# Cross-attention keys projected transposed and kept as float32, with 64-row float32 scores

**Profiler page.** How to read it: one execution, slowest core, us unless ns; L and a number is a source line. 1 busy time by engine, 2 the same in 40 slices (tenths; PEclk the granted TensorE clock), 3 DMA queues, 4 the chain that set the end, 5 groups by cost and what they waited for, 6 DMA issues and landing times. The chain is left out here.

```text
span 1390.0 us, 18492 instructions; the slowest of 8 cores (1370.0 to 1390.0 us)
## 1 busy us (share of the span) xinstructions
PE 1212.5 (87%) x6715; PEld 805.7 (58%) x6715; DVE 969.5 (70%) x1836; ACT 461.4 (33%) x724; POOL 512.0 (37%) x457
## 2 busy tenths in 40 slices
PE   6999999999989997998798999966888777878747
PEld 5576675675666775656575656733555453347622
DVE  6777586586686887657866546976878772768841
ACT  3242232232222232222132212214988891731011
POOL 2444343343344443323333333313656651051200
PEclk9899999899999998999899999988999997986769
DMA  9799997979848657514489995889999978985000
GB/s 264 214 242 229 242 237 231 241 215 253 198 107 247 127 133 209 128 46 107 106 282 250 245 293 128 226 177 281 322 323 323 324 250 269 331 262 173 1 5 4
DMA packets 186377, 286.53 MB, mean 206 GB/s; under 512 B 16360, under 2 KB 117352, under 8 KB 186160
## 3 DMA queue, kind: packets, MB, share of 16 engines
q1 hardware_dynamic: 165264, 232.48, 62.5%
q10 hardware_dynamic: 21024, 52.88, 11.8%
HBM read 219.62 MB, written 65.71 MB: 205 GB/s over the span
## 5 line engine op out<-in xcount | busy, mean ns | idle before, releaser
L347 PE MATMUL banks<-kv_w_hi,kv_ctxT_hi 128*128 128x512 f32 x808 | 346.9, 429 | 27.0 <-POOL kv_ctxT_lo L410 14.5
L347 PE MATMUL banks<-kv_w_hi,kv_ctxT_lo 128*128 128x512 f32 x808 | 327.7, 406 | 0.0
L347 PE MATMUL banks<-kv_w_lo,kv_ctxT_hi 128*128 128x512 f32 x808 | 327.2, 405 | 0.0
L425 POOL TENSOR_TENSOR kv_kn<-kv_kn,kv_ks 128x512 f32<-128x512 f32 (+1 forms) x101 | 106.0, 1049 | 377.0 <-DVE kv_kn L475 377.0
L347 PEld LDWEIGHTS banks<-kv_w_hi,kv_ctxT_hi 128*128 128x128 f32 x808 | 159.4, 197 | 94.3 <-issue 49.8
L403 ACT CAST kv_k<-kv_r 128x512 bf16<-128x512 f32 (+1 forms) x101 | 62.1, 615 | 384.1 <-DVE kv_r L483 384.1
L410 POOL TENSOR_TENSOR kv_ctxT_lo<-kv_ctxT,kv_ctxT_hi 128x512 fp32r<-128x512 f32 (+1 forms) x101 | 130.8, 1295 | 156.0 <-ACT kv_ctxT_hi L379 156.0
L347 PEld LDWEIGHTS banks<-kv_w_hi,kv_ctxT_lo 128*128 128x128 f32 x808 | 159.0, 197 | 36.5
L347 PEld LDWEIGHTS banks<-kv_w_lo,kv_ctxT_hi 128*128 128x128 f32 x808 | 160.1, 198 | 29.0 <-issue 1.0
L467 DVE TENSOR_TENSOR kv_kn<-banks,kv_bias 128x512 f32<-128x512 f32 (+1 forms) x101 | 69.4, 687 | 116.6 <-PE banks L347 116.3
L430 POOL TENSOR_TENSOR kv_k<-kv_r,kv_k 128x512 bf16<-128x512 f32 (+1 forms) x101 | 117.2, 1160 | 25.4 <-ACT kv_k L403 25.4
(11 more groups left out here) (400 smaller groups left out, 1854.8 us busy)
## 6 DMA issues: line engine op xcount, KB each, us to landing
kv_ctxT<-ctxT SPq DMA_DIRECT2D x50, 512.0 KB, 11.9
v_d<-kv_values SPq DMA_DIRECT2D x25, 1024.0 KB, 6.7
kA_d<-kv_k SPq DMA_DIRECT2D x50, 512.0 KB, 9.4
common<-ctxT SPq DMA_DIRECT2D x24, 1024.0 KB, 15.2
common<-ctx ACTq DMA_DIRECT2D x48, 512.0 KB
common<-kA_d SPq DMA_DIRECT2D x44, 512.0 KB, 13.2
ca_values<-v_d ACTq DMA_DIRECT2D x24, 544.0 KB, 8.7
kB_d<-kv_k SPq DMA_DIRECT2D x25, 512.0 KB, 11.6
```

The costliest lines, as they stand in the source:

```text
L347: last = self.env.nc.tensor.matmul(bank, a[:, c, :], b[:, c, f], start=c == 0 and m == 0, stop=c == ND - 1 and m == 2)
L425: nc.gpsimd.tensor_tensor(heads, heads, repeat(self.ks[j % 2][0:n, 0, :].rearrange("p (h a) -> p h a", a=1), 2, HD), ALU.mult).then_inc(se ...
```

**Timings so far.**

- device time, median of 3 (lowest to highest): 1377.6 us (1377.12 to 1378.9)
- span of the profiled execution, slowest core: 1390.0 us
- cores, span: 1370.0 to 1390.0 us
- PE busy: 1212.5 us (87%)
- DVE busy: 969.5 us (70%)
- POOL busy: 512.0 us (37%)
- ACT busy: 461.4 us (33%)
- HBM read, written: 219.62 MB, 65.71 MB

**Task.**

```python
def _fq_sym(x, axis):
    s = jnp.maximum(jnp.max(jnp.abs(x), axis=axis, keepdims=True) / 127.0, 1e-08)
    return jnp.clip(jnp.round(x / s), -127.0, 127.0) * s

q = (x @ Wq + bq).reshape(1, B * N, H, hd)               # hd = 32, H = 16
kv = (cond @ Wkv + bkv).reshape(1, -1, 2, H, hd)         # 12808 keys, 512 -> 1024
k, v = kv[:, :, 0], kv[:, :, 1]
q, k, v = _fq_sym(q * scale, -1), _fq_sym(k, -1), _fq_sym(v, over the keys)
attn = softmax(einsum('bhqd,bhkd->bhqk', q, k))
attn = _fq_unsigned(attn, axis=-1)                       # 255 steps a row
out = einsum('bhqk,bhkd->bhqd', attn, v) @ Wp + bp
```

**Change tried.**

- **Projection.** Values are projected as before, one tile an event. Keys are projected transposed, with the weights as the stationary operand and 512 context rows (a group of four tiles) as the moving one: one block of 128 key channels an event, again 12 matmuls of 512 columns. The four transposes of an event go. The high and low context tiles are held for two groups of four tiles in place of three tiles.
- **Rounding.** ScalarE takes the block out of PSUM with its bias; VectorE finds the scales over 32 channels with a transposing reduce, spreads the scale and its inverse with two 32x32 transposes and multiplies; ScalarE adds and subtracts the rounding constant in two operations; GpSimd multiplies back.
- **Store.** The keys stay float32, 4 bytes an element, in a layout by pair of heads, range and half of range; each block is stored by two DMAs of 64 partitions. The three planes go.
- **Scores.** A range of keys of one pair lies with its even groups of 512 keys on partitions 0 to 63 and its odd groups on 64 to 127. For 1024 keys there are two float32 matmuls of 64 rows, one for each half of the partitions and into a bank each, in place of four bfloat16 ones of 128 rows. The queries are transposed in float32.
- Early scores (those taken before the stage) are made in chunks of 1024 rather than 512, over four events rather than two, and there are 105 events rather than 103; the weights of the values are loaded first.

```diff
-        self.kA_d = nc.dram_tensor("kA_d", [D, 2, KEYS], BF16, kind="Internal").ap()
-        self.kB_d = nc.dram_tensor("kB_d", [D * KEYS], BF16, kind="Internal").ap()
+        self.k_d = nc.dram_tensor("k_d", [NP, -(-KEYS // (4 * BANK)), 2, 2 * HD, 2 * BANK], F32, kind="Internal").ap()
...
-    LAG, AHEAD = 2, 2
+    AHEAD = 2
     FIRST = 3
-    EVENTS = KT + LAG
-    SPLITS, RAW = 3, 3
+    EVENTS = KT + 4
+    RAW = 3
+    KB = 6
+    BLOCK_AT, LAST_AT = (0, 1, 2, 3), (0, 0, 1, 2)
...
-        self.c_hi, self.c_lo = ([sb(f"ctxT_{n}{i}", [P, ND, P], F32R) for i in range(self.SPLITS)] for n in ("hi", "lo"))
-        self.w_hi, self.w_lo, self.bkv = sb("w_hi", [P, ND, 2 * D], F32R), sb("w_lo", [P, ND, 2 * D], F32R), sb("bias", [P, 2 * D])
-        self.k3 = sb("k3", [P, 2, 3, ND, GT * P], BF16)
-        self.kn = [sb(f"kn{i}", [P, D]) for i in range(3)]
-        self.ks = [sb(f"ks{i}", [P, 2, H]) for i in range(2)]
-        self.r1 = sb("r1", [P, ND, P])
+        self.c_hi, self.c_lo = ([sb(f"ctxT_{n}{i}", [P, ND, GT * P], F32R) for i in range(2)] for n in ("hi", "lo"))
...
+        self.kb = [sb(f"keys{i}", [P, GT * P]) for i in range(self.KB)]
+        self.ks = [sb(f"ks{i}", [P, 2, GT * P // HD]) for i in range(2)]
+        self.over_inv, self.over_scale = sb("over_inv", [P, GT * P]), [sb(f"over_scale{i}", [P, GT * P]) for i in range(2)]
...
+        self.blocks = [[] for _ in range(self.EVENTS + 2)]
+        for g in range(self.GROUPS):
+            for b in range(ND):
+                at = self.BLOCK_AT if g < self.GROUPS - 1 else self.LAST_AT
+                self.blocks[self.group(g)[-1] + at[b]].append((g, b))
+        self.place = {block: i for i, block in enumerate(block for at in self.blocks for block in at)}
...
-        t = j - self.LAG
-        if t >= 0 and t == self.group(t // GT)[-1]:
-            g = t // GT
-            sp.wait_ge(self.lo_ready, t + 1)
-            k0, w = g * GT * P, self.width(g)
-            third, at = plane_three(self.env, k0)
-            for a in range(3):
-                dst = self.env.kA_d[:, a, k0:k0 + w] if a < 2 else third[:, at:at + w]
-                sp.dma_start(dst.rearrange("(g p) k -> p g k", p=P), self.k3[:, g % 2, a, :, 0:w]).then_inc(self.k_stored[g % 2], 16)
-
-    def tiles_stored(self, j):
-
-        return min(sum(self.group(g)[-1] < j - self.LAG for g in range(self.GROUPS)) * self.GT, KT)
-
-    def keys_stored(self, eng, tiles):
-
-        groups = -(-tiles // self.GT)
-        for i in range(2):
-            eng.wait_ge(self.k_stored[i], 48 * len(range(i, groups, 2)))
+        for i, g, b in self.blocks_at(j - 2):
+            sp.wait_ge(self.kd_ready, i + 1)
+            w, r, half, at = self.width(g), g // 4, g % 2, g % 4 // 2 * BANK
+            for n in range(2):
+                sp.dma_start(self.env.k_d[2 * b + n, r, half, :, at:at + w],
+                             self.kb[i % self.KB][n * 2 * HD:(n + 1) * 2 * HD, 0:w]).then_inc(self.k_stored[i % self.KB], 16)
...
-    def project(self, j, bank, side):
-
-        hi, lo, f = self.c_hi[j % self.SPLITS], self.c_lo[j % self.SPLITS], slice(side * D, (side + 1) * D)
+    def project_values(self, j):
+
+        g, cols = j // self.GT, self.in_group(j)
+        hi, lo, bank = self.c_hi[g % 2], self.c_lo[g % 2], self.vbank[j % 2]
         for c in range(ND):
             for m, (a, b) in enumerate(((hi, self.w_hi), (hi, self.w_lo), (lo, self.w_hi))):
                 if j == 0 and m == 0:
-                    self.env.nc.tensor.wait_ge((self.wk_ready, self.wv_ready)[side], c + 1)
-                last = self.env.nc.tensor.matmul(bank, a[:, c, :], b[:, c, f], start=c == 0 and m == 0, stop=c == ND - 1 and m == 2)
+                    self.env.nc.tensor.wait_ge(self.wv_ready, c + 1)
+                last = self.env.nc.tensor.matmul(bank[0:self.rows(j), :], a[:, c, cols], b[:, c, D:2 * D], start=c == 0 and m == 0, stop=c == ND - 1 and m == 2)
         return last
 
+    def project_keys(self, i, g, b):
+
+        hi, lo, w = self.c_hi[g % 2], self.c_lo[g % 2], self.padded(g)
+        for c in range(ND):
+            for m, (a, x) in enumerate(((self.w_hi, hi), (self.w_lo, hi), (self.w_hi, lo))):
+                if i == 0 and m == 0:
+                    self.env.nc.tensor.wait_ge(self.wk_ready, c + 1)
+                last = self.env.nc.tensor.matmul(self.kbank[i % 2][:, 0:w], a[:, c, b * P:(b + 1) * P], x[:, c, 0:w], start=c == 0 and m == 0, stop=c == ND - 1 and m == 2)
+        return last
+
     def tensor(self, pe, j):
-        nc, ident = self.env.nc, self.env.ident
         if j < KT:
             pe.wait_ge(self.lo_made, j + 1)
             if j >= 2:
-                pe.wait_ge(self.k_used, j - 1)
-            self.project(j, self.kbank[j % 2], 0).then_inc(self.k_full, 1)
-        t = j - self.LAG
-        if t >= 0:
-            pe.wait_ge(self.kd_ready, t + 1)
-            if t >= 1:
-                pe.wait_ge(self.r1_ready, t)
-            n = self.rows(t)
-            for g in range(ND):
-                last = nc.tensor.transpose(self.kTbank[:, g * P:g * P + n], self.kn[t % 3][0:n, g * P:(g + 1) * P], ident[0:n, 0:n])
-            last.then_inc(self.kT_full, 1)
-        if j < KT:
-            if j >= 2:
                 pe.wait_ge(self.v_ready, j - 1)
-            self.project(j, self.vbank[j % 2], 1).then_inc(self.v_full, 1)
+            self.project_values(j).then_inc(self.v_full, 1)
+        for i, g, b in self.blocks_at(j):
+            if i >= 2:
+                pe.wait_ge(self.k_out, i - 1)
+            self.project_keys(i, g, b).then_inc(self.k_full, 1)
...
     def scalar_split(self, act, t):
-        g = t // self.LG
-        act.wait_ge(self.raw_loaded[g % self.RAW], 16 * (g // self.RAW + 1))
-        if t >= self.SPLITS:
-            act.wait_ge(self.v_full, t - self.SPLITS + 1)
-        n = self.rows(t)
-        self.env.nc.scalar.copy(self.c_hi[t % self.SPLITS][:, :, 0:n], self.raw[g % self.RAW][:, :, self.in_load(t)]).then_inc(self.hi_made, 1)
+        n, g, k = t // self.LG, t // self.GT, self.rows(t)
+        act.wait_ge(self.raw_loaded[n % self.RAW], 16 * (n // self.RAW + 1))
+        if t % self.GT == 0 and g >= 2:
+            act.wait_ge(self.k_full, self.place[(g - 2, ND - 1)] + 1)
+        self.env.nc.scalar.copy(self.c_hi[g % 2][:, :, self.in_group(t)], self.raw[n % self.RAW][:, :, self.in_load(t)]).then_inc(self.hi_made, 1)
...
     def scalar(self, act, j):
         nc = self.env.nc
+        for i, g, b in self.blocks_at(j):
+            if i == 0:
+                act.wait_ge(self.bias_loaded, 16 * (1 + ND))
+            act.wait_ge(self.k_full, i + 1)
+            if i >= self.KB:
+                act.wait_ge(self.k_stored[i % self.KB], 32 * (i // self.KB))
+            nc.scalar.activation(self.kb[i % self.KB][:, 0:self.padded(g)], self.kbank[i % 2][:, 0:self.padded(g)], ACT.Identity,
+                                 bias=self.bk[:, b:b + 1]).then_inc(self.k_out, 1)
         if self.FIRST <= j + self.AHEAD < KT:
             self.scalar_split(act, j + self.AHEAD)
-        t = j - self.LAG
-        if t >= 0:
-            g, n = t // self.GT, self.rows(t)
-            if t % self.GT == 0 and g >= 2:
-                act.wait_ge(self.k_stored[g % 2], 48 * (g // 2))
-            act.wait_ge(self.kT_full, t + 1)
-            src = self.kTbank.rearrange("p (g k) -> p g k", g=ND)[:, :, 0:n]
-            nc.scalar.copy(self.k3[:, g % 2, 0, :, self.in_group(t)], src).then_inc(self.hi_ready, 1)
-            act.wait_ge(self.r1_ready, t + 1)
-            nc.scalar.copy(self.k3[:, g % 2, 1, :, self.in_group(t)], self.r1[:, :, 0:n]).then_inc(self.mid_ready, 1)
+        for i, g, b in self.blocks_at(j - 1):
+            kb = self.kb[i % self.KB][:, 0:self.padded(g)]
+            act.wait_ge(self.kn_ready, i + 1)
+            nc.scalar.activation(kb, kb, ACT.Copy, bias=MAGIC).then_inc(self.k_rounded, 1)
+            act.wait_ge(self.k_rounded, 2 * i + 1)
+            nc.scalar.activation(kb, kb, ACT.Copy, bias=-MAGIC).then_inc(self.k_rounded, 1)
...
-            n = self.rows(j)
-            heads = self.kn[j % 3][0:n, :].rearrange("p (h d) -> p h d", h=H)
-            pool.wait_ge(self.kn_ready, j + 1)
-            nc.gpsimd.tensor_tensor(heads, heads, repeat(self.ks[j % 2][0:n, 0, :].rearrange("p (h a) -> p h a", a=1), 2, HD), ALU.mult).then_inc(self.kd_ready, 1)
-        t = j - self.LAG
-        if t >= 0:
-            g, n = t // self.GT, self.rows(t)
-            pool.wait_ge(self.mid_ready, t + 1)
-            nc.gpsimd.tensor_tensor(self.k3[:, g % 2, 2, :, self.in_group(t)], self.r1[:, :, 0:n], self.k3[:, g % 2, 1, :, self.in_group(t)],
-                                    ALU.subtract).then_inc(self.lo_ready, 1)
+        for i, g, b in self.blocks_at(j - 1):
+            w = self.padded(g)
+            pool.wait_ge(self.k_rounded, 2 * (i + 1))
```

(126 more changed lines are left out.)

90 lines of the change are left out of this document (45 added, 45 removed).

**After the run.** New time over old: 0.957, so faster.

The changed kernel is faster: 1320.9, 1315.7 and 1323.2 us against 1377.1 to 1389.0 us before; the ratio is 0.957 (95% interval 0.952 to 0.962), 60 us less. Three more of its executions, the profiled one among them, are left out of this comparison, since one die ran at a clearly lower granted clock in them and they took 1362.7 to 1428.2 us. The traces are read on core 3, which has nearly the same clock in both (0.931 before, 0.944 after).

A forecast was written before the change was run, and what follows sets the result against it. TensorE was taken to bound the first stage and the DMA engines the cross-attention stage. 1377.6 - 45 - 20 gave about 1313 us, put at 1318 us as both terms may be partly taken back; range 1285 to 1350 us.

The forecast's parts named there:

- The first term: First stage, up to 935 us: removing the 404 key transposes and part of the waiting before them saves 45 us.
- the second: Cross-attention stage: keys shrink from 6 to 4 bytes an element, and the stage gives 20 us.
- The step on the transposes' own time: First stage: of 63.3 us busy in transposes, partly overlapping the neighbouring matmuls, about 35 us go.
- The step on the waits: First stage: 10 of the 24 us of waiting before the transposes go; other dependencies and the new hand-over leave some.
- the longer hand-over of a key block: Projection events: it stalls them and takes back the first stage's gain; part of the slower case, about 1395 us.
- The step on the cross-attention stage: Cross-attention: DMA engines are full; 13.1 MB fewer key bytes are worth 40 us, VectorE and ScalarE allow some 30, forecast 20.
- The step that a chunk's scores would cost as before: Cross-attention: with both array halves working at once, float32 scores cost a chunk about 0.85 us as before; thought likely.
- the slower side that the prediction warned of: Cross-attention: two 64-row matmuls run one after the other, 1.6 us a chunk, 70 us more TensorE work; slower had chance 0.07.

The follow-up runs named there:

- scores of one pass: Changed kernel with score matmuls on the upper 16 bits of the same float32 words, as bfloat16; the cross-attention stage took 176.1 us, 2.9 us less.

**Why the prediction was right, and where its terms were off.**

**The outcome.** The forecast was 1318 us (1285 to 1350), and the kernel took 1315.7 to 1323.2 us, 60 us less than before (ratio 0.957). On core 3 the gain was 70 us: 56 us up to the start of the cross-attention stage, where 45 were forecast, and 16 us in it, where 20 were. That the sum came so close is partly luck. The first term was too small and the second too large, and in each of the three executions the slowest core, at a granted clock of 0.92 to 0.93, took 16 to 23 us longer than the fastest one, at 0.94.

**The main cause is that TensorE no longer transposes keys in the projection events, and no longer waits for them.** TensorE sets the pace there. An event got 0.71 us shorter in the mean at full granted clock, and the kernel before with nothing but the transposes and their two waits left out got 0.70 us shorter, while it still stored 6 bytes a key element and did all of the old rounding and splitting on VectorE and GpSimd. The new projection has as many matmuls as the old one, but delivers the keys with their channels on the partitions.

**The step on the transposes' own time was right.** I counted 35 us for it. With the transposes left out of the kernel before and their waits kept, 97 events took 30 us less (851.5 to 821.6 us at granted clocks of 0.964 and 0.968). With four transposes put back into 93 events of the changed kernel, they took 32 us more (860.0 us, against 827.8 us for the same projection without them). A group of four costs 0.49 us in most events, and less or nothing where TensorE would have waited anyway.

**The step on the waits was mis-sized.** The profile puts 24 us of idle time in front of the transposes, and I took 10 of them, since other dependencies would leave some. They left little: with the transposes already gone, the changed kernel without the waits took 21 us less over 97 events than the kernel before with them (814.5 to 793.1 us at granted clocks of 0.975 and 0.976; it also differs in the rest of the change), and at full clock the waits were worth 0.29 us an event in the mean, 28 us over 97. So the row of the profile was about right and the discount was wrong. The waits are not spread evenly: most events lose nothing by them and a few lose up to 5 us.

**The new order of the projection took nothing back.** I feared that the longer hand-over of a key block would. On core 3 the last values' projection ended 65.7 us earlier and the first transposed attention weights came only 55.8 us earlier, which looks like 9.9 us lost. But the changed kernel had put off work: it began its fourth event 7.8 us earlier with no keys projected, and had key blocks to do until 844.7 us, behind the last values at 828.3 us, 48 short matmuls for a last group of 8 keys among them.

**The step on the cross-attention stage held: fewer bytes are what it gained from.** I argued that the DMA engines (share 0.98) bound the stage, that VectorE and ScalarE at 84% would stop the gain at about 30 us, and put 20 us. It gave 15.6 us, 194.6 to 179.0 us. The kernel before, with the loads of the third plane left out and everything else as it was, took 177.6 us for the stage (17.0 us less), so the bytes account for all of the gain. The stop came sooner than I took it: with the loads alone left out VectorE and ScalarE stood at 93 and 94% after a gain of 17 us, and in the changed kernel it was TensorE that stopped it.

**The step that a chunk's scores would cost as before was mis-sized, and with it what bounds the stage.** The two halves of the array do work at once: a chunk's scores take 1.06 us as two float32 matmuls of 64 rows, and over all 128 rows the same two take 1.80 us, with which the stage became 50 us longer. That is the slower side that the prediction warned of, and it did not come. The Trainium skill, "TensorE: Matmul & The Clock Gate", Part 3 on packing small matmuls, says that matmuls in different row groups of the array run concurrently, and gives 3.07 times for four of 32 rows; the trace agrees, with 1.7 times (1.80 / 1.06) for two of 64 rows in float32. But before the change a chunk's scores took 0.87 us, and the 0.19 us more filled TensorE: it is busy for 158 of 158 us in the stage's steady part, and the stage follows its clock (179.0 us at a granted clock of 1.00, 189.5 and 190.9 us on the two cores with 0.92 and 0.91).

**The next limit is close behind.** With scores of one pass TensorE was busy for 111 of 153 us and the stage took only 2.9 us less, with VectorE and ScalarE at 94 and 95%. I had expected 8 to 14 us from it. The Trainium skill, "TensorEngine Tiling (Array Packing)", Performance Considerations, warns that after packing the copy out of PSUM may become the bottleneck; the trace of the one-pass kernel agrees, with 31 us of waits of the score matmuls for VectorE's evictions.

**What stays open.** Without the transposes and their waits the kernel before gained 22 us in whole time on a slower chip (1407.0 against 1429.0 us), where 39 us were gained in 97 events alone. Its granted clock, as a mean of the eight cores, was low, 0.86 to 0.87. So was that of the changed kernel with one-pass scores on the same chip (0.86 to 0.87 in four of six executions), while the three kernels with transposes in their events had 0.89 to 0.91 there in most. Whether denser work on TensorE brings the lower clock was not tried. Nor was it tried whether VectorE or ScalarE is the one that stops the stage once TensorE is relieved.

**What to carry to other kernels.**

Where TensorE sets the pace, look for a projection with its operands exchanged before paying for transposes, and price the transposes with the waits that they hang on: here 30 us for the transposes and 21 to 28 us for the waits. To price a wait, leave out the work and keep the wait, and compare a long stretch at the same granted clock besides the single events: a mean over events hides that most lose nothing and a few lose 5 us. An engine that is shown busy throughout can be the bound and still have little to give: here 47 us less of its work gave 2.9 us, since two engines beside it stood at 93 and 92%. Cores with different granted clocks in one execution tell whether TensorE sets the pace of a stage.

**What the runs showed of the hardware.**

- Two float32 matmuls of 64 rows and 512 columns, on the two halves of the partitions and into two banks, took 1.06 us together; two over all 128 rows took 1.80 us.
- Four 128x128 float32 transposes between projection matmuls lengthened an event by about 0.49 us in 46 of 54 cases.
- A transposing reduce of 128x512 float32 took VectorE 703 ns, against 686 ns for a plain one, and a 32x32 transpose of 128x512 with a repeated source 669 to 712 ns.
- The same kernel took 1377.7, 1379.9 and 1429.0 us (medians) in three sets of runs, the last on another chip at a lower granted clock (mean of the cores 0.89 to 0.90 in most executions, against 0.94 in the second set). The event by event comparison at a granted clock of 1.00 agreed within 0.05 us across chips for kernels with the same projection.
